# Byte-wide row transfers, a shallower max loop and unread TensorE products in a four-layer graph kernel

## The edit

The numbers of slot sources and destinations are also stored as bytes (`slotrow8`), and the score loop and the attention loop spread and compare these in place of 16-bit rows. The max loop's parts lie closer together, its reset rows are issued by ScalarE's queue and not by SyncE's, and its buffers for the next loop are filled and cleared ahead of the join. Unread TensorE products are added behind the look-ups of the score loop (from batch 28 on) and ahead of some node stages; those of the attention loop and of the sum loop are split into two parts. The diff, cut:

```diff
+        slotrow8 = dram("slot_byte_rows", [2, NT, P], U8)
+        row8 = T[1][0:GT, 1024:1280].bitcast(U8).rearrange("p (w g s) -> p w g s", w=2, g=NG4)
+        padded = T[1][0:GT, 1280:1792].rearrange("p (g s) -> p g s", g=NG4)
-        srow = oh[:, :, :, :].rearrange("p a b d -> p (a b d)").bitcast(BF16).rearrange("p (s w c) -> p s w c", s=4, w=2)
+        srow = oh[:, 0:2].rearrange("p a b d -> p (a b d)").bitcast(U8).rearrange("p (s w c) -> p s w c", s=4, w=2)
+        drow8 = ear[:, 0, :].bitcast(U8).rearrange("p (s c) -> p s c", s=4)
...
+                    for q in range(2):
+                        sp.dma_start(slotrow8.rearrange("w (g p) s -> p w g s", g=NG4)[:, q], row8[:, q]).then_inc(rowsd_out, 16)
...
-            def resets_of(k):
-                if k >= 4:
-                    sp.wait_ge(qm["scanned"], k - 3)
-                sp.dma_start(rz[:, k % 4], resets[k * B:(k + 1) * B].rearrange("t h s -> (t h) s")).then_inc(resets_in[k % 4], 16)
-            for k in range(4):
-                resets_of(k)
             for k in range(NB):
-                if k >= 8:
-                    resets_of(k - 4)
                 sp.wait_ge(qm.gath[k % 4], 16 * B * (k // 4 + 1))
                 sp.wait_ge(values_out[k % 4], 16 * (k // 4))
                 sp.dma_start(vals[k].rearrange("p (j d) -> p j d", j=B), kvring[:, k % 4, :, D:2 * D]).then_inc(values_out[k % 4], 16)
-            for k in range(NB - 4, NB):
-                resets_of(k)
-            join.to("tr_zero")
-            for k in range(NB):
+            sp.wait_ge(qm["node"], NB)
+
+            def values_back(k):
...
+            for k in range(4):
+                values_back(k)
+            join.to("tr_zero")
+            for k in range(4, NB):
+                values_back(k)
...
+                ch(V.tensor_scalar(row8[:, 0], row16[:, 0], 0.0, None, ALU.add))
+                ch(V.tensor_scalar(padded, row16[:, 1], 0.0, 256.0, ALU.is_lt, ALU.mult))
+                ch(tt(padded, padded, row16[:, 1], ALU.add))
+                ch(V.tensor_scalar(row8[:, 1], padded, 0.0, None, ALU.add))
...
-                V.tensor_scalar(oT[:, t.h, 0], drow[:, t.s4], iota_p, None, ALU.is_equal).then_inc(qa["onehotT"], 1)
+                V.tensor_scalar(oT[:, t.h, 0], drow8[:, t.s4], iota_p, None, ALU.is_equal).then_inc(qa["onehotT"], 1)
...
-            run(dve, [(3, tr_score), (9, acc_max(NHEAD)), (5, scan_max), (1, max_dst_onehots), (6, end_onehots)])
+            run(dve, [(3, tr_score), (6, acc_max(NHEAD)), (4, scan_max), (1, max_dst_onehots), (4, end_onehots)])
...
-                act.dma_start(srow[:, t.s4], slotrow[:, bass.ds(t.k * B, B), :].rearrange("w t s -> w (t s)").unsqueeze(0)
+                act.dma_start(srow[:, t.s4], slotrow8[:, bass.ds(t.k * B, B), :].rearrange("w t s -> w (t s)").unsqueeze(0)
...
-                act.dma_start(drow[:, t.s4], slotrow[1:2, bass.ds(t.k * B, B), :].rearrange("w t s -> w (t s)")
+                act.dma_start(drow8[:, t.s4], slotrow8[1:2, bass.ds(t.k * B, B), :].rearrange("w t s -> w (t s)")
...
-            run(act, [(7, picked), (0, max_rows_in)])
+            def resets_of(t):
+                if t.late(4):
+                    act.wait_ge(qm["scanned"], t.n - 3)
+                act.dma_start(rz[:, t.s4], resets[bass.ds(t.k * B, B)].rearrange("t h s -> (t h) s")).then_inc(resets_in[t.s4], 16)
+            run(act, [(0, max_rows_in), (4, picked), (1, resets_of)])
+            act.wait_ge(qm["onehotT"], NB)
+            for k in range(4):
+                act.dma_start(drow[:, k], slotrow[1:2, k * B:(k + 1) * B, :].rearrange("w t s -> w (t s)").to_broadcast([P, B * P])).then_inc(drin[k], 16)
             join.to("tr_zero")
...
+            wide_b = iota_b[:, :].unsqueeze(1).to_broadcast([P, 4, P])
+
+            def warm_up(bank, n):
+                for _ in range(n):
+                    M.matmul(ps[:, bank, :].rearrange("p (j d) -> p j d", j=4), iota_b[:, :], wide_b, start=True, stop=True)
...
                     run(pe, [(2, sums_T), (0, edge_terms)], l)
+                    warm_up(3, 10)
...
-            run(pe, [(2, lookups), (0, value_products)], head=HEADK)
+            def busy_beside(t):
+                if isinstance(t.k, int) and t.k < 4 * HEADK:
+                    return
+                for _ in range(3):
+                    M.matmul(ps[:, 3, 0:368], iota_b[:, :], KP[:, :, :].rearrange("p i c -> p (i c)")[:, 0:368], start=True, stop=True)
+            run(pe, [(2, lookups), (0, value_products), (2, busy_beside)], head=HEADK)
...
+            def busy_after(n, w):
+                return lambda t: keep_busy(n, w)
...
-                keep_busy(3, 368)
+                keep_busy(2, 368)
             keep_busy(14, 368)
-            run(pe, [(8, att_sums), (3, att_lookups)], tail=STAY)
+            run(pe, [(8, att_sums), (3, att_lookups), (8, busy_after(1, 368))], tail=STAY)
...
-            run(pe, [(8, max_sums), (2, max_lookups), (4, turn_scores), (6, turn_maxima)])
+            run(pe, [(5, max_sums), (2, max_lookups), (4, turn_maxima), (3, turn_scores)])
+            pe.wait_ge(qm["scores"], NB)
+            pe.wait_ge(qm["scanned"], NB)
+            for _ in range(6):
+                M.matmul(ps[:, 2, :].rearrange("p (j d) -> p j d", j=4), iota_b[:, :], iota_b[:, :].unsqueeze(1).to_broadcast([P, 4, P]), start=True, stop=True)
+            pe.wait_ge(qm["picked"], NB)
+            pe.wait_ge(qm["onehot"], NB)
+            for z in range(6):
+                M.matmul(ps[:, z, :], zero_b, any_b, start=True, stop=False)
             join.to("tr_zero")
-            for z in range(7):
-                M.matmul(ps[:, z, :], zero_b, any_b, start=True, stop=False)
+            M.matmul(ps[:, 6, :], zero_b, any_b, start=True, stop=False)
...
-                keep_busy(9, 176)
-            keep_busy(28, 176)
-            run(pe, [(6, tr_into), (3, tr_lookups)])
+                keep_busy(5, 176)
+            keep_busy(14, 176)
+            run(pe, [(6, tr_into), (3, tr_lookups), (6, busy_after(4, 176))])
...
             run(pe, [(4, sums(qp, D + 1, pair(D + 1))), (2, nd_mp)])
+            warm_up(0, 10)
             pe.wait_ge(qp["acc"], NB * B)
```

More of the change, by code:

```diff
@@ L665, in _ @@
                 if l == 1:
-                    sp.wait_ge(rowsd_out, 16 * (2 + NG4))
+                    sp.wait_ge(rowsd_out, 16 * (4 + NG4))
             for r in range(NREL):
@@ L1831, in tr_rows_in @@
             def tr_rows_in(t):
+                if isinstance(t.k, int) and t.k < 4:
+                    return
                 if t.late(4):
```

## The program it belongs to

```python
# layer 1: relational attention, 5 edge types
for r in range(5):
    e = Qn[tgt] @ a_q + Kn[src] @ a_k            # a score for each edge
    e = where(e >= 0, e, 0.2 * e)
    e_m = where(edge_type == r, e, -1e30)
    e_max = segment_max(e_m, tgt)
    e_exp = exp(e_m - e_max[tgt])
    attn = e_exp / (segment_sum(e_exp, tgt)[tgt] + 1e-10)
    h += segment_sum(where(edge_type == r, Vn[src] * attn, 0), tgt)
# layer 2: transformer attention, 8 heads
scores = (Q[dst] * kt[src, edge_type]).sum(-1) / sqrt(16) * mu[:, edge_type].T
smax = segment_max(scores, dst)
ex = exp(scores - smax[dst])
w = ex / (segment_sum(ex, dst)[dst] + 1e-10)
agg = segment_sum(V[src] * w, dst)
```

## The kernel as it stood

| | us |
|---|---|
| median of 3 runs | 4788.01 (4786.7 to 4799.82) |
| profiled execution | 4790.7 |
| its span in the trace | 4789.0 |
| TensorE busy, share of the span | 3045.6, 64% |
| VectorE | 2695.7, 56% |
| ScalarE | 719.8, 15% |
| GpSimd | 2802.6, 59% |

### One profiled run, no edit

The page is one execution under the profiler, slowest core; times in us unless marked ns, Lnnn a source line. Parts: engine busy times, 40 slices in busy tenths (PEclk is TensorE's granted clock), DMA queues, the critical chain, the costliest instruction groups (busy, mean ns, idle before and its releaser), DMA issues.

```text
span 4789.0 us, 84208 instructions
## 1 busy us (share of the span) xinstructions
PE 3045.6 (64%) x20404; PEld 2683.3 (56%) x20405; DVE 2695.7 (56%) x8095; ACT 719.8 (15%) x1742; POOL 2802.6 (59%) x2911
## 2 busy tenths in 40 slices
PE   0000098886777767777664547767776888677776
PEld 0000088885666656666453336546665788566665
DVE  5200088886444444444667966646766566755553
ACT  1000022222111111111210035410000000411111
POOL 2777767774777747777067777047776000077772
PEclk9999999997555555555765579975555899878886
DMA  6333256664323232233386267276666343033332
GB/s 225 77 94 76 75 156 162 159 159 84 91 79 79 79 62 79 79 79 81 84 219 174 85 181 189 70 204 186 187 186 155 112 127 104 18 92 92 92 92 43
DMA packets 619627, 558.51 MB, mean 117 GB/s; under 512 B 234011, under 2 KB 516216, under 8 KB 619384
## 3 DMA queue, kind: packets, MB, share of 16 engines
q0 software_dynamic: 99328, 211.51, 19.3%
q1 hardware_dynamic: 384440, 225.57, 16.4%
q10 hardware_dynamic: 135744, 120.11, 9.2%
HBM read 414.92 MB, written 141.96 MB: 116 GB/s over the span
## 4 chain that ended last, share of the span: by engine, by line
POOL 41%; issue 21%; PE 18%; DVE 9%; DMA 8%; SPq 1%; DVEq 1%; ACT 1%; POOLq 0%; ACTq 0%
POOL ring L821 28%; POOL arena L851 7%; POOL slot_records L807 5%; PE ps L2283 3%; PE ps L2128 3%; PE ps L2150 2%; DMA oh<-slot_rows 2%; DMA arena<-in_edge_attr 2%; DMA ring<-table_gine,idx 2%; DVE arena L867 1%; PE ps L2085 1%; PE ps L2284 1%; DVE oh L867 1%; SPq L612 1%; PE ps L2246 1%
## 5 line engine op out<-in xcount | busy, mean ns | idle before, releaser
L821 POOL DMA_INDIRECT ring<-table_gine,idx x1248 | 1177.6, 944 | 494.5 <-issue 373.4
L821 POOL DMA_INDIRECT ring<-table_msg,idx x416 | 395.6, 951 | 624.0 <-DMA table_msg<-arena 497.5
L867 DVE TENSOR_TENSOR mraw<-ps,ring 128x512 f32<-128x512 f32 x416 | 287.2, 690 | 700.4 <-DMA ring<-table_gine,idx 471.3
L1990 PE MATMUL ps<-oh,msg 128*128 128x128 f32 x1664 | 421.0, 433 | 275.3 <-DVE HA L867 200.5
L867 DVE TENSOR_TENSOR HA<-HA,ps 128x128 f32 (+1 forms) x1664 | 474.5, 285 | 178.1 <-DVE HA L867 149.1
L851 POOL DMA_INDIRECT arena<-table_keys_values,idx x416 | 394.2, 948 | 305.9 <-DVEq L188 175.7
L1957 PE MATMUL ps<-wt,ear 65*128 65x128 f32 x2496 | 515.8, 375 | 83.9 <-DVE mraw L867 66.9
L1990 PEld LDWEIGHTS ps<-oh,msg 128*128 128x128 f32 x1664 | 362.6, 321 | 333.3 <-DVE HA L867 305.5
L1957 PEld LDWEIGHTS ps<-wt,ear 65*128 65x128 f32 x2496 | 477.6, 284 | 104.2 <-DVE mraw L867 71.2
L807 POOL DMA_INDIRECT slot_records<-arena,slotr x400 | 384.9, 962 | 210.0 <-issue 123.5
L842 POOL DMA_INDIRECT HA<-table_rel,idx x320 | 348.9, 1090 | 244.1 <-DMA table_rel<-arena 146.9
(11 more groups left out here) (383 smaller groups left out, 6185.9 us busy)
## 6 DMA issues: line engine op xcount, KB each, us to landing
ear<-edge_attr_T SPq DMA_DIRECT2D x312, 128.0 KB
ear<-slot_rows ACTq DMA_DIRECT2D x312, 128.0 KB
oh<-slot_rows ACTq DMA_DIRECT2D x104, 256.0 KB, 5.6
slot_values<-arena SPq DMA_DIRECT2D x104, 256.0 KB
ring<-slot_values SPq DMA_DIRECT2D x104, 256.0 KB, 3.1
slot_records<-msg SPq DMA_DIRECT2D x32, 650.0 KB, 11.5
arena<-slot_records SPq DMA_DIRECT2D x104, 200.0 KB
edge_attr_T<-arena ACTq DMA_DIRECT2D x104, 192.0 KB
```

The costliest lines, as they stand in the source:

```text
L821: pool.indirect_dma_start(out=ring[:, k % 4, j, 0:width], out_offset=None, in_=table[:, :], in_offset=bass.IndirectOffsetOnAxis(ap=idx[:, ...
L867: return V.tensor_tensor(o, x, y, op)
L1990: ins = M.matmul(ps[:, 4 + t.s4, j * P:(j + 1) * P], msg[:, t.s4, j, 0:D], oh[:, t.s4, j, :], start=True, stop=True)
```

## Timing with the edit

Change in run time: -1.6%.

The changed kernel takes 4721.35 us (median of 4 runs, 4719.36 to 4723.56), the kernel before 4793.91 us beside it (4786.7 to 4805.42): a ratio of 0.9842, with a 95% interval of 0.9818 to 0.9865. The profiled executions have spans of 4719.2 and 4789.0 us, so 69.8 us are to be found in the traces.

| stretch | before, us | after, us | difference |
|---|---|---|---|
| up to the score loop | 2354.4 | 2352.2 | -2.2 |
| score loop | 241.8 | 209.1 | -32.7 |
| scores joined, up to the attention loop | 199.5 | 199.0 | -0.5 |
| attention loop | 258.8 | 257.5 | -1.3 |
| node stage | 108.7 | 108.7 | 0.0 |

What follows compares the result with a forecast made beforehand. The prediction saw waits, not a full engine, limiting the score loop, with VectorE the limit afterwards, and max-loop gathers waiting for scores. Its terms summed to -98 us, giving 4,690 us, 8 times in 10 between 4,620 and 4,755.

Steps and rivals of the forecast that it cites:

- Score loop: Score loop: byte rows halve the largest transfer, unread products raise the clock, VectorE becomes the limit at 1.85 us a batch; -35 us.
- The one-hot with a byte source: Score loop, VectorE: the one-hot slows from 507 ns to an estimated 750 ns, between no change and a doubled 1,014 ns.
- Max loop: Within the max loop: gathers wait for scores; issuing reset rows early from ScalarE and three turns fewer give -30 us.
- End of the max loop: At the max loop's end: three turns fewer and early reset rows, with work moved ahead of the join, give -15 us.
- Sum loop: Last of the four loops, PE busy 294.64 of 334.00 us: spreading the fillers gives -10 us.
- Attention loop: Attention loop: a smaller transfer and a filler behind the look-ups hide some of PE's 63 us idle time; -5 us.
- Warmed node stages: Node stages with unread products ahead of them: -5 us.
- Making the byte rows: Producing the byte copies of the rows: costs 2 us.

## Afterwards

### Why the prediction was right, and where it was wrong

The forecast was 4,690 us in a range of 4,620 to 4,755; the kernel takes 4721.35. The direction and the largest term held. The main cause of the gain is the score loop: 241.8 us became 209.1, which is 32.7 of the 69.8 us between the traces. It takes both parts. Without the unread products the loop took 226.6 us, with 16-bit rows 230.9 us.

- Score loop, forecast -35 us, measured -32.7. The step was that byte rows end the wait for the transfer, that the products lift the clock, and that VectorE is then the limit at 1.85 us a batch. The one-hot's wait for rows fell to nothing, the clock from batch 28 on rose to 1.00, and VectorE is busy 124.87 of 131.30 us there, at 1.93 us a batch. With five products in place of three the loop took 209.4 us, so TensorE has room left. The clock's part is told by the window behind batch 28: 0.56 before, 1.00 after, 0.57 with the products taken away. The Trainium skill, in "TensorE: Matmul & The Clock Gate", section "What's actually happening", says that the gate is set by how busy TensorE has been recently; the three windows agree, as only the second has the unread products. The last stretch of the kernel before does not agree: there TensorE was busy for 38 us without a gap, and the clock stayed at 0.50.
- The one-hot with a byte source, estimated at 750 ns, took 789. The Trainium skill, in "VectorE: DVE Perf Modes", section "What auto-detection actually checks", allows the fastest mode only where every tensor is 16-bit, and a mode with half its rate where that fails but a single source and the destination are in SBUF; the one-hot of 1,024 columns went from 514 ns with 16-bit rows to 789 ns with bytes in the same loop, which agrees.
- Max loop, forecast -30 us within it: this step failed. GpSimd was idle for 125 of 494 us in this loop, and I took that for waits for the scores. From first to last gather the loop took 523.5 us and takes 521.4. GpSimd needs 0.95 us a gather and 0.30 us between two, four times a batch, which is 5.0 us, and these gaps of 0.30 us are the idle time; one wait of 4.1 us was for scores. Ending the 54.1 us that VectorE waited ahead of the scan let it wait 84.7 us for the keys instead. The row that showed this was at hand: 97.5 us of GpSimd's idle time, all of it "issue", which is time in which an engine waits for nothing that the profile shows.
- End of the max loop, forecast -15 us, measured -12.0. The old lags alone give back 5.4 us, the work behind the join 1.8 us. The rest was not separated; in the trace of the kernel before, the last scan begins 13 us behind the landing of the last gathers, since the last reset rows were issued behind it, and with the reset rows on ScalarE's queue and the old lags it begins 6 us behind.
- Sum loop, forecast -10 us, measured -6.9: sized too large, and in part luck. The same loop took 346.9 to 358.9 us in kernels that share its code, as the clock rose earlier or later in its first 32 us. At a clock of 1.00 the spread fillers bring a batch from 3.12 to 3.09 us, about 3.5 us over the loop.
- Attention loop, forecast -5 us from a smaller transfer and from fillers that hide TensorE's idle time, measured -1.3: a term sized too large. TensorE's idle time fell from 63.1 to 53.1 us, but its products took 8.7 us more. The chain of waits through this loop is made of TensorE's own products (45.2% its sums, 20.3% the unread ones). The one-hot went from 373 to 495 ns.
- Warmed node stages, forecast -5 us: sized too small. The last stretch alone gives 12.5 us. Without its ten products it took 79.6 us against 66.4, since its products ran at 0.72 us a pair in place of 0.42. With the same code it took 68.6 to 73.3 us in five other kernels, so the size of this gain is in part luck too. The two earlier warmed stages, from the last gather's issue on, took 1.0 and 2.1 us less than before (46.8 and 81.1 us).
- Making the byte rows, forecast at 2 us: the pass over the edges that holds this work took 3.2 us longer from first to last gather (523.1 us).

The forecast sum was -98 us, and the failed step in the max loop is 28 of the 28 us by which it missed. The errors of the other terms cancel, and that is luck: the warmed node stages gave more than forecast, most other terms less. The gain is 1.6% of the time; where 2% is the least that counts as faster, this is "same", to which the forecast had given 0.07.

### What to carry to other kernels

A loop that no engine fills can have two waits in series: take both away, and test each by itself, since here the byte rows alone gave 15.2 us, the unread products alone 10.9 us, and both 32.7. Before a group's idle time is counted as a price, look at how many waits it is made of: one of 175.7 us ahead of a loop says nothing of the loop, and 0.3 us behind every instruction is that engine's own pace. A few unread wide products right ahead of a chain of dependent products can pay for themselves where the profile shows that chain at the half clock: here ten of them cost 3.67 us and gave back 6 to 13 us net. Where the clock rises at another moment in two kernels, compare the pace of a batch at the same clock (here 3.12 and 3.09 us) and not the lengths of the loops.

### What the hardware showed that was not expected

- The last stretch of the kernel before runs its fp32 products end to end for 38 us at a granted clock of 0.50, and the clock never rose. With ten wide unread bf16 products ahead, the same chain began at 0.42 us a pair; 20 us later the pairs went back to 0.72 us. The chain of waits of the changed kernel:

```profile
4667.20 3.67 PE ps L2044 x10
...
4690.18 0.42 PE ps L2428 x2
...
4690.70 0.72 PE ps L2427 x2
```

- The rise of the clock comes at different times in kernels with the same code: the first 32 us of the sum loop had means from 0.50 to 0.79, worth 12 us.
- GpSimd's gathers got slower beside the byte one-hot, 1,033 ns (1,076 without the unread products) against 962 ns beside the 16-bit one. The Trainium skill, in "Advanced Engine Details and Errata", section "Mode Summary", notes that VectorE's second port is shared with GpSimd and that two-port VectorE instructions and GpSimd's block each other; a one-hot that lasts 789 in place of 514 ns would fit. The cause is not shown: in the attention loop the one-hot went from 373 to 495 ns too, and the gathers there took 996 ns before and 1,001 after. In the changed kernel this costs nothing, since these gathers are not on its chain of waits. They are close behind, though: with five unread products a batch in the score loop they make up 61% of the chain through the attention loop.
- The last gathers of a loop land late. In the changed kernel's max loop the last four batches landed 4.8, 8.2, 9.8 and 12.2 us behind their last issue, those ahead of them about 3 us behind it; in the last message loop the last four took 5.7, 7.6, 9.1 and 10.0 us. The end of each such loop waits for it. The cause is not shown.
